# Seam sums on 32-partition groups, and the last batch's third layer tile by tile

**Profiler page.** One profiled execution on the slowest core, in us unless ns is written; L12 is line 12 of the kernel. 1 busy time (PEld: TensorE's weight loads), 2 busy tenths in 40 slices (PEclk: granted clock), 3 DMA queues, 4 the chain that ended last, 5 costly groups with the idle time before them and its releaser, 6 DMA issues.

```text
span 333.5 us, 6416 instructions
## 1 busy us (share of the span) xinstructions
PE 329.5 (99%) x2416; PEld 231.1 (69%) x2416; DVE 251.9 (76%) x556; ACT 171.7 (51%) x313; POOL 29.5 (9%) x49
## 2 busy tenths in 40 slices
PE   8999999999999999999999999999999999999996
PEld 7866665786577766686577865787566865777665
DVE  5897989879987799688996799697996766426122
ACT  4498957376525762356624664358614645234110
POOL 5301200120010200120000200101001200100000
PEclk9999999999999999999999999999999999999999
DMA  6950040002300131002300122001200100001001
GB/s 212 313 145 0 1 139 23 9 33 74 96 9 2 43 112 58 2 0 90 108 9 0 41 68 99 0 0 44 63 11 0 34 8 2 0 2 41 2 0 41
DMA packets 15660, 16.15 MB, mean 48 GB/s; under 512 B 2375, under 2 KB 13859, under 8 KB 15639
## 3 DMA queue, kind: packets, MB, share of 16 engines
q1 hardware_dynamic: 15257, 15.52, 14.7%
q10 hardware_dynamic: 382, 0.34, 0.4%
HBM read 9.96 MB, written 2.73 MB: 38 GB/s over the span
## 4 chain that ended last, share of the span: by engine, by line
PE 96%; DVE 2%; POOL 0%; issue 0%; ACT 0%; DVEq 0%; POOLq 0%
PE psQ L1374 24%; PE psQ L1375 24%; PE psQ L1466 7%; PE psB L1276 5%; PE psA L1276 5%; PE psB L1367 4%; PE psA L1234 3%; PE psQ L1261 2%; PE psQ L1383 2%; PE psB L1287 2%; PE psQ L1477 2%; PE psA L1367 2%; PE psA L1349 2%; PE psB L1374 1%; PE psB L1375 1%; PE psQ L1255 1%
## 5 line engine op out<-in xcount | busy, mean ns | idle before, releaser
L1374 PE MATMUL psQ<-r0h,w 128*128 128x333 f16 x505 | 143.8, 304 | 0.0
L1375 PE MATMUL psQ<-r0l,w 128*128 128x333 f16 x505 | 143.7, 304 | 0.0
L780 DVE SCALAR_TENSOR_TENSOR edge<-gray,taps,edge 128x512 f32<-128x512 f32 x96 | 67.1, 745 | 1.7 <-ACT edge L484 1.3
L567 ACT ACTIVATE r<-psQ 128x666 f16<-128x666 f32 x32 | 23.2, 725 | 87.3 <-PE psQ L1375 70.1
L1374 PEld LDWEIGHTS psQ<-r0h,w 128*128 128x128 f16 x505 | 48.8, 97 | 26.1 <-issue 3.6
L1375 PEld LDWEIGHTS psQ<-r0l,w 128*128 128x128 f16 x505 | 48.9, 97 | 22.9
L1003 DVE SCALAR_TENSOR_TENSOR r<-psQ,r 128x666 f16<-128x666 f32 x32 | 27.3, 852 | 37.7 <-ACT r L567 37.4
L1003 DVE SCALAR_TENSOR_TENSOR r0l<-psQ,r0h 128x666 f16<-128x666 f32 x24 | 20.4, 852 | 8.9 <-ACT r0h L567 8.7
L1466 PE MATMUL psQ<-w,r 128*128 128x256 f16 x224 | 26.7, 273 | 0.0
L451 POOL TENSOR_TENSOR rs<-var,neg_half 128x3 f32<-128x3 f32 x7 | 8.7, 1236 | 175.8 <-DVE var L968 175.8
L1466 PEld LDWEIGHTS psQ<-w,r 128*128 128x128 f16 x224 | 21.7, 98 | 2.9
(11 more groups left out here) (201 smaller groups left out, 513.7 us busy)
## 6 DMA issues: line engine op xcount, KB each, us to landing
img<-in_x_dram SPq DMA_DIRECT2D x7, 768.0 KB, 4.9
gray<-gray SPq DMA_DIRECT2D x12, 225.8 KB
out_dram<-outb SPq DMA_DIRECT2D x7, 256.0 KB
k_raw<-in_L_ffn_k_dram SPq DMA_DIRECT2D x1, 1024.0 KB, 6.4
w_in<-in_w_pack_dram SPq DMA_DIRECT2D x1, 704.0 KB, 7.8
h<-in_txt_dram SPq DMA_DIRECT2D x8, 77.0 KB
out_dram<-outb SPq DMA_DIRECT2D x7, 77.0 KB
img<-in_x_dram SPq DMA_DIRECT2D x4, 128.0 KB, 3.0
```

The costliest lines, as they stand in the source:

```text
L567: act_fn(dst[:, 2 * q:2 * q + 2, 0:S], src[:, :, 0:S], ACT.Relu).then_inc(done.sem, 1)
L780: V.scalar_tensor_tensor(edge[c][:], gray[:, par, dy, :, dx:dx + D], taps[:, tap:tap + 1], edge[c][:], ALU.mult, ALU.add).then_inc(edge_ac ...
L1374: mm(dst, lhs, high[:, k, 0:S], start=first, stop=False)
L1375: return mm(dst, lhs, low[:, k, 0:S], start=False, stop=last)
```

**Old kernel.**

| what | value |
|---|---|
| device time, median of 3 | 335.28 us (335.1 to 335.66) |
| profiled execution, its own time | 335.4 us |
| its span in the trace | 333.5 us |
| TensorE busy | 329.5 us, 99% |
| VectorE busy | 251.9 us, 76% |
| ScalarE busy | 171.7 us, 51% |
| chain that ended last, share of TensorE | 96% |
| load of the second weight matrix (1024 KB), issue to landing | 6.4 us |

**Task.**

```python
# 8 images of 3x256x256, 77 text rows of 256 for each
gray = sum(w[c] * x[:, c])
e0, e1 = conv3x3(gray, scharr[0]), conv3x3(gray, scharr[1])    # SAME padding
h = concat([(abs(e0) + abs(e1)) / 2, txt], axis=1)             # 333 tokens of 256
h = h + mixer(layernorm(h))      # gated state mixer with a scan over the tokens
h = h + ffn(layernorm(h))        # three layers of +1/-1 weights, relu between
```

**Patch.** Three taps of a filter's row now stand on four groups of 32 partitions, one group for each filter and half, and so do the three rows of a seam; each seam product uses its own group's three partitions. One `seam_w` of 255 columns serves all four, cut at column 0 or 127. The taps and seam rows need four copies each where there were one and two. The products of image 0 are ordered anew, VectorE's small operations in that stretch too. The last batch's layer 3 finishes its two image tiles first, and then makes the text in two products' groups of 128 columns, each with its own finish.

```diff
-        taps3 = sb("taps3", [3, 2, 3])
-        seam_w = sb("seam_w", [P, 2, 2, P])
-        seam = sb("seam", [P, 2, 2, D])
+        taps3 = sb("taps3", [P, 1])
+        seam_w = sb("seam_w", [P, 2 * P - 1])
+        seam = sb("seam", [P, 2, D])
...
-        LAST3 = (Q[1][:, 0, 0:D], Bk[:, 0, 0:D], Q[1][:, 1, 0:D])
+        LAST3 = (Q[1][:, 0, 0:D], Bk[:, 0, 0:D])
+        LAST_TEXT = (Q[1][:, 1, 0:P], Bk[:, 1, 0:P])
...
+        def SEAM_AT(c, j):
+            return 32 * (2 * c + 1 - j)
+
         def three_shifts(row):
...
-                sp.dma_start(seam[0:3, n, 0], three_shifts(gray[0:1, n, 1, 1, 0:D])).then_inc(seam_rows[n], 16)
-                if n:
-                    sp.dma_start(seam[0:3, n, 1], three_shifts(gray[P - 1:P, n, 1, 0, 0:D])).then_inc(seam_rows[n], 16)
+                for c in range(2):
+                    lo = SEAM_AT(c, 0)
+                    sp.dma_start(seam[lo:lo + 3, n], three_shifts(gray[0:1, n, 1, 1, 0:D])).then_inc(seam_rows[n], 16)
+                    if n:
+                        lo = SEAM_AT(c, 1)
+                        sp.dma_start(seam[lo:lo + 3, n], three_shifts(gray[P - 1:P, n, 1, 0, 0:D])).then_inc(seam_rows[n], 16)
 
             def store(n):
...
-                sp.dma_start(taps3[:], row_pack[0:18].rearrange("(c y x) -> x c y", c=2, y=3)).then_inc(ld_taps3, 16)
             load_image(1, 1)
+            sp.wait_ge(taps3_clear, 1)
+            with nc.allow_non_contiguous_dma(reason="three taps of a row, on three partitions"):
+                for c in range(2):
+                    for j in range(2):
+                        lo, tap = SEAM_AT(c, j), 9 * c + 6 * (1 - j)
+                        sp.dma_start(taps3[lo:lo + 3], row_pack[tap:tap + 3].unsqueeze(1)).then_inc(ld_taps3, 16)
             sp.wait_ge(h0_clear, 1)
             load_text(0)
             sp.dma_start(rows_all[:], row_pack.partition_broadcast(P)).then_inc(ld_rows, 16)
             sp.dma_start(cols[:], col_pack).then_inc(ld_col, 16)
-            sp.wait_ge(seam_clear, 2)
...
             nc.gpsimd.memset(table_in[:], 0.0).then_inc(table_set, 1)
+            nc.gpsimd.memset(taps3[:], 0.0).then_inc(taps3_clear, 1)
...
             nc.gpsimd.memset(seam_w[:], 0.0).then_inc(seam_clear, 1)
-            nc.gpsimd.memset(seam[:], 0.0).then_inc(seam_clear, 1)
             nc.gpsimd.memset(neg_half[:], -0.5).then_inc(pow_const, 1)
             nc.gpsimd.memset(minus_one[:], -1.0).then_inc(pow_const, 1)
             pool.wait_ge(seam_clear, 1)
-            pool.wait_ge(ld_taps3, 16)
-            nc.gpsimd.tensor_scalar(seam_w[0:3, :, 0, P - 1], taps3[:, :, 2], 0.5, 0.0, ALU.mult, ALU.add).then_inc(seam_w_set, 1)
-            nc.gpsimd.tensor_scalar(seam_w[0:3, :, 1, 0], taps3[:, :, 0], 0.5, 0.0, ALU.mult, ALU.add).then_inc(seam_w_set, 1)
+            pool.wait_ge(ld_taps3, 64)
...
             wait(act, gray_sum, 0, 2)
-            act.wait_ge(seam_clear, 2)
-            act.dma_start(seam[0:3, 0, 1], three_shifts(gray[P - 1:P, 0, 1, 0, 0:D])).then_inc(seam_rows[0], 16)
+            for c in range(2):
+                lo = SEAM_AT(c, 1)
+                act.dma_start(seam[lo:lo + 3, 0], three_shifts(gray[P - 1:P, 0, 1, 0, 0:D])).then_inc((seam_rows[0], seam_last)[c], 16)
...
-            act.wait_ge(last_fin, NT)
+            act.wait_ge(last_fin, 2 + NF)
             act.dma_start(out[B - 1, H:S], outb[0:TXT, 2]).then_inc(last_out, 16)
...
                 wait_before(dve, st_out, n)
-                for t in range(NT):
-                    rows = P if t < 2 else TXT
+                for t in range(2):
                     dve.wait_ge(last_f3, t + 1)
-                    V.scalar_tensor_tensor(outb[0:rows, t], LAST3[t][0:rows], s_all[0:rows, 1:2], h1[0:rows, par, t],
+                    V.scalar_tensor_tensor(outb[:, t], LAST3[t], s_all[:, 1:2], h1[:, par, t],
+                                           ALU.mult, ALU.add).then_inc(last_fin, 1)
+                for f in range(NF):
+                    part = slice(f * P, (f + 1) * P)
+                    dve.wait_ge(last_f3, 3 + f)
+                    V.scalar_tensor_tensor(outb[0:TXT, 2, part], LAST_TEXT[f][0:TXT], s_all[0:TXT, 1:2], h1[0:TXT, par, 2, part],
                                            ALU.mult, ALU.add).then_inc(last_fin, 1)
...
             dve.wait_ge(sgn_set, 1)
             V.tensor_scalar(sgn[:], sgn[:], 2.0, -1.0, ALU.mult, ALU.add).then_inc(sgn_set, 1)
             tile_stats_first(2)
+            tile_moments_first(2)
+            tokens_first(0, 0)
             dve.wait_ge(sgn_set, 2)
             V.tensor_scalar(w1_aff[:, 0:1], sgn[:, 1:2], 2.0 * H2_SCALE, None, ALU.mult).then_inc(aff_set, 1)
+            tile_stats_first(0)
             V.tensor_scalar(w1_aff[:, 1:2], sgn[:, 1:2], -H2_SCALE, None, ALU.mult).then_inc(aff_set, 1)
-            tile_moments_first(2)
+            tile_moments_first(0)
+            tile_bias_first(2)
+            tokens_first(0, 1)
             dve.wait_ge(ld_col, 16)
             V.tensor_tensor(mix_scale[:], col_g.unsqueeze(2).to_broadcast([P, NF, 3]), col_mixw, ALU.mult).then_inc(mid_const, 1)
+            tile_stats_first(1)
             V.tensor_tensor(mix_shift[:], col_b.unsqueeze(2).to_broadcast([P, NF, 3]), col_mixw, ALU.mult).then_inc(mid_const, 1)
-            tokens_first(0, 0)
+            tile_moments_first(1)
             dve.wait_ge(mid_const, 2)
             V.tensor_scalar(end_shift[:], mix_shift[:, :, 0:3:2], -1.0, None, ALU.mult).then_inc(mid_const, 1)
             V.tensor_tensor(mid_shift[:], mix_shift[:, :, 0], mix_shift[:, :, 1], ALU.add).then_inc(mid_const, 1)
-            tile_stats_first(0)
             dve.wait_ge(mid_const, 4)
             V.tensor_tensor(mid_bias[:], mid_shift[:], mix_shift[:, :, 2], ALU.add).then_inc(mid_const, 1)
-            tile_moments_first(0)
-            tile_bias_first(2)
             dve.wait_ge(mid_const, 5)
             V.tensor_tensor(mid_bias[:], mid_bias[:], col_mixb, ALU.add).then_inc(mid_const, 2)
-            tokens_first(0, 1)
-            tile_stats_first(1)
-            tile_moments_first(1)
             normalize_first(0)
             V.tensor_scalar(var1[:, 0], mom1[:, :, 1], EPS, None, ALU.add).then_inc(first_var, 1)
...
             def conv_seam(n, c, j):
-                mm(conv_out(n, c, j), seam_w[:, c, j], seam[:, n, j], start=False, stop=True).then_inc(first_conv, 1)
+                rows = slice(SEAM_AT(c, j), SEAM_AT(c, j) + 3)
+                col = j * (P - 1)
+                mm(conv_out(n, c, j), seam_w[rows, col:col + P], seam[rows, n], start=False, stop=True).then_inc(first_conv, 1)
 
             def project_part(dst, w, f, k):
...
             def layer3_last(n, ks):
 
-                for t in range(NT):
-                    rows = P if t < 2 else TXT
+                for t in range(2):
                     for k in ks:
                         for part, half in enumerate((r1h, r1l)):
-                            last = mm(LAST3[t][0:rows], half[:, k, t * P:t * P + rows], w2[:, k],
+                            last = mm(LAST3[t], half[:, k, t * P:(t + 1) * P], w2[:, k],
                                       start=(k == 0 and part == 0), stop=(k == NH - 1 and part == 1))
                     if ks[-1] == NH - 1:
                         last.then_inc(last_f3, 1)
+
+            def layer3_last_text(n):
+
+                for f in range(NF):
+                    for k in range(NH):
+                        for part, half in enumerate((r1h, r1l)):
+                            last = mm(LAST_TEXT[f][0:TXT], half[:, k, 2 * P:S], w2[:, k, f * P:(f + 1) * P],
+                                      start=(k == 0 and part == 0), stop=(k == NH - 1 and part == 1))
+                    last.then_inc(last_f3, 1)
 
             def gated_inputs(n):
...
                     layer3_last(b, early)
                     wait(pe, r1l_ok, b, NPAIR)
                     layer3_last(b, late)
+                    layer3_last_text(b)
...
             pe.wait_ge(band_set, 3)
             for j in range(2):
                 conv_rows(0, 0, j, 2)
-            for dx in range(2):
+            for dx in range(3):
                 pe.wait_ge(band_set, 4 + dx)
-                for j in range(2):
-                    conv_rows(0, 1, j, dx)
-            pe.wait_ge(seam_w_set, 2)
-            pe.wait_ge(seam_rows[0], 32)
-            conv_seam(0, 0, 0)
-            pe.wait_ge(band_set, 6)
-            conv_rows(0, 1, 0, 2)
-            conv_seam(0, 1, 0)
-            conv_seam(0, 0, 1)
-            conv_rows(0, 1, 1, 2)
+                conv_rows(0, 1, 0, dx)
+            conv_rows(0, 1, 1, 0)
+            pe.wait_ge(seam_w_set, 1)
+            pe.wait_ge(seam_rows[0], 48)
+            for c, j in ((0, 0), (1, 0), (0, 1)):
+                conv_seam(0, c, j)
+            for dx in range(1, 3):
+                conv_rows(0, 1, 1, dx)
+            pe.wait_ge(seam_last, 16)
             conv_seam(0, 1, 1)
```

(13 more changed lines are left out.)

**Forecast.** The prediction took TensorE's sums at the start of image 0 to set the time where the change acts first; 335.28 less 0.45 (mixer's tap), less 0.15 to 0.2 (end), gave about 334.65 us; predicted 334.6 us, range 333.8 to 335.5.

**Outcome.** New time over old: 1.0057, so slower.

The kernel after takes 336.78 us (median of 5, 336.53 to 338.61) and the kernel before 335.28 us beside it: ratio 1.0057, 95% interval 1.0043 to 1.007, so 1.5 us slower. The span of the profiled execution is 334.7 us (333.5 us before).

A forecast was written before the change was run, and what follows sets the result against it.

The forecast's parts named there:

- Image 1's copies and products are off the path: Image 1's seam copies and products: claimed off the path, as TensorE waits for the mixer there; no cost entered.
- Three products side by side cost 0.5 to 0.8 us and not 1.3 us: Image 0's seam sums on TensorE: on groups of 32 partitions three can overlap, 0.5 to 0.8 us instead of 1.3 us.
- The doubled copies only delay the second weight matrix by 0.6 us, and take back part of a gain: SyncE's queue: load about 0.6 us later, ScalarE's conversion ending at about 16.45 us, so the mixer's tap gains about 0.45 us.
- The last token comes 0.5 to 0.8 us earlier: Start of image 0: overlapped seam sums bring VectorE's last token 0.5 to 0.8 us earlier.
- The tail gains 0.1 us and a little more: Kernel's end: final VectorE step 0.48 to about 0.35 us, text products still 1.75 us; 0.1 us plus a little from stores.
- The way to a slower time that the prediction named: Kernel's end: 32 narrow products bound by weight loads, about 0.1 us each, 1.4 us more, 336.1 us; chance of slower 0.13.

**Why the prediction was wrong.**

The forecast was 334.6 us, 0.7 us faster; measured were 336.78 us, 1.5 us slower and outside the range. Two parts of the change cost about 0.67 us each: the seam products on groups of partitions, and the copies that these groups need. The kernel after with all its seam products back on 128 partitions (full rows) was 0.83 us above before and not 1.50 us; the intervals of the two ratios just overlap (1.002 to 1.0046, and 1.0043 to 1.007), but the traces show 0.60 us of it at two products. The kernel before with the new copies alone was 0.67 us slower (ratio 1.0021, interval 1.0011 to 1.003). With the new orders of TensorE's and VectorE's work alone (0.14 us slower) and the new last layer 3 alone (0.23 us faster by the medians), neither of which its interval separates from nothing, the parts add up to 0.67 + 0.67 + 0.14 - 0.23 = 1.25 us of the 1.50 us. The remaining 0.25 us is within the intervals.

- **Image 1's copies and products are off the path.** This is the step that failed: it put them at nothing. For the pair near 18 us the products themselves did cost nothing (1.28 us with the band product behind them, 1.29 us before). But from the mixer's output product to layer 1, where image 1's two lone seam products lie (31 and 33 us), the kernel after takes 6.55 us, before 5.95 us, and with full rows again 5.95 us. These 0.60 us are most of what the groups cost. And with full rows again the pair had to wait for image 1's copies and ended 1.37 us after the product ahead of it in place of 0.86 us.
- **Three products side by side cost 0.5 to 0.8 us and not 1.3 us.** Nearly so: they took 0.64 us to the next band product, and 0.84 us with the way in and out, a gain of 0.46 us. What the sum had no term for, and what made image 1's two products dear, is the change of shape (from 128 partitions to three and back) around a product that stands alone; the fourth one of image 0 is another. TensorE's weight load stands idle 0.33 us before a product on three partitions that follows one on 128, and 0.33 us again before the next one on 128, and so loses its lead of about 0.2 us. A lone product thus cost 0.82 us in place of 0.43 us, a loss of 0.39 us, and image 0's stretch of four seam and six band products took 4.25 us where it took 4.32 us before: a gain of 0.07 us. The kernel before could have warned: over its whole trace the weight load stood idle 3.6 us ahead of seven visits to the 64 by 64 products, about 0.5 us for each. The Trainium skill, page "TensorEngine Tiling (Array Packing)", section Tiling Modes, says that a change of the tiling mode drains TensorE, while a change of tile within a mode doesn't. The trace agrees: 0.33 us of idle weight load at each such change, none between the products of a triple.
- **The doubled copies only delay the second weight matrix by 0.6 us, and take back part of a gain.** Its issue came 0.76 us later and ScalarE waited 0.96 us for it, but the mixer's tap did not hang on it: in the trace after ScalarE then stood idle 0.48 us for the transposes of the second tile. The taps' copies were not priced at all; the operation on them began 3 us later (8.92 us against 5.88 us), and the weights made of them were still ready 2.2 us ahead of the first seam product. Image 1's seam rows held the weight load 0.64 us with full rows again; the 0.36 us after, near 18.4 us, are hardly more than the 0.33 us of a change of shape. The copies alone lose 0.67 us in timing. That they cost is shown; how it divides among the copies stays open.
- **The last token comes 0.5 to 0.8 us earlier.** It came 0.29 us later in the trace (14.24 us against 13.95 us). The first band product began at 5.76 us and not at 5.41 us there, because the first small load landed later; in the traces of the other runs it began at 5.26 to 5.41 us, so this isn't put down to the change. Counted from the first seam product, the token came 2.84 us and not 3.27 us later: 0.43 us of the gain was there, and the way from the token to the transposes, longer by 0.40 us in this trace, took it back.
- **VectorE's small operations.** Their new order was not priced. It holds back the first tile's norm, and in the traces the second half's token needs 2.92 us to its transposes and not 2.52 us. In timing no difference was seen: 336.07 us with the old order and 336.02 us with the new one, both on full rows.
- **The tail gains 0.1 us and a little more.** Right in the traces: the last VectorE step took 0.35 us, the 32 narrow products about 1.8 us, and the stretch from layer 1 to the end shrank by 0.23 to 0.25 us. The timing of the tail alone doesn't separate this gain from none. The way to a slower time that the prediction named, narrow products bound by weight loads at 0.1 us each, did not come: they took 0.056 us each. The time came out slower, by other ways.

**What to carry to other kernels.**

Before small products are moved to part of TensorE's rows, count the changes of shape and not the products: here the weight load stood idle 0.33 us on the way in and 0.33 us on the way out, so three together gained 0.46 us and each lone one lost 0.39 us. Data laid out on more groups of partitions needs more copies; look for what is behind them and ahead of them in the queue, as copies of a few bytes landed 3 us later when they were issued behind a 768 KB load and not ahead of it. Where a change has several parts, time each alone: here a part with a gain in the trace went in with two that lost.

**What was not expected of the hardware.**

With image 1's seam products alone back on 128 partitions, the profiled execution is the slowest of its six (339.22 us). TensorE stood idle 1.32 us, until the seam rows of image 0 were there, and then the granted clock was at about half, the lower level of 1.2 GHz, for some 7 us. TensorE's timeline, and then the windows (busy us of PE, PEld, DVE, ACT and POOL with counts, granted clock, DMA share, GB/s):

```profile
11.67 0.71 PE L1285 MATMUL psQ<-seam,seam_w 3*128 3x256 f32 x6 [1.32 <-DMA seam<-gray]
```

```profile
10.40:12.30 1.90, 0.63 (x6) 0.34 (x6) 1.90 (x3) 0.00 (x0) 1.75 (x4) 1.00 1.07 373
12.30:15.30 3.00, 3.00 (x9) 1.57 (x6) 2.24 (x13) 0.94 (x3) 1.32 (x3) 0.52 1.08 366
15.30:19.20 3.90, 3.90 (x11) 3.01 (x11) 2.52 (x14) 2.00 (x3) 1.48 (x2) 0.50 0.74 220
19.20:23.00 3.80, 3.73 (x25) 3.15 (x24) 2.42 (x9) 2.09 (x5) 0.04 (x1) 0.99 0.80 241
```

Here a late small copy was followed by a loss much longer than its wait. Of the 34 executions of the five kernels with the new copies six took over 337 us; of the 65 executions of the kernels with the old copies (before, its new tail alone, its new orders alone) none took over 336.1 us. The clock doesn't explain the other five: their mean granted clock was 0.999 or 1.0, and 0.989 only in the one of 339.22 us. In the other one over 337 us with a trace, the kernel before with the new copies alone at 337.78 us, VectorE waited 1.88 us ahead of a gray sum of image 0, for a cause that the trace does not name. Why such times come with the new copies stays open. For this reason medians are compared above.
